# Second and third layernorm of a decoder layer, one batch per step in place of groups of four

**Trace summary.** The page is one execution under the profiler, slowest core; times in us unless marked ns, Lnnn a source line. Parts: engine busy times, 40 slices in busy tenths (PEclk is TensorE's granted clock), DMA queues, the critical chain, the costliest instruction groups (busy, mean ns, idle before and its releaser), DMA issues.

```text
span 259.1 us, 6927 instructions
## 1 busy us (share of the span) xinstructions
PE 202.1 (78%) x2502; PEld 125.8 (49%) x2502; DVE 181.2 (70%) x488; ACT 125.8 (49%) x257; POOL 143.3 (55%) x285
## 2 busy tenths in 40 slices
PE   7798586769878578887878889789978779384791
PEld 2544143646656355564555555556656445151340
DVE  5798737665687466887877786985583897738673
ACT  1215000254666545576675666654576356320562
POOL 6686941987543724766587577421242237802485
PEclk9999959855999959999999999987899999978599
DMA  6546430454025104315604423400000000100001
GB/s 180 140 126 176 105 103 0 107 141 126 5 59 152 45 19 110 92 37 150 181 19 114 123 52 80 125 5 4 1 4 5 4 0 22 40 0 20 22 22 40
DMA packets 23079, 17.85 MB, mean 69 GB/s; under 512 B 3485, under 2 KB 22534, under 8 KB 23046
## 3 DMA queue, kind: packets, MB, share of 16 engines
q1 hardware_dynamic: 22518, 17.15, 24.8%
q10 hardware_dynamic: 528, 0.26, 0.3%
HBM read 3.41 MB, written 1.05 MB: 17 GB/s over the span
## 4 chain that ended last, share of the span: by engine, by line
PE 42%; DVE 30%; POOL 13%; issue 8%; ACT 3%; DMA 2%; POOLq 0%; ACTq 0%; DVEq 0%
DVE smax L964 15%; PE ps_x L624 10%; PE ps_single L590 7%; DVE xh L925 6%; PE ps_pair L531 5%; PE ps_single L567 3%; PE ps_pair L569 3%; PE ps_pair L608 3%; PE ps_pair L472 3%; POOL rstd L1074 2%; POOL two L1131 2%; PE ps_y L672 2%; POOL rest L1110 2%; DVE stats L837 2%; PE ps_pair L548 2%
## 5 line engine op out<-in xcount | busy, mean ns | idle before, releaser
L964 DVE TENSOR_REDUCE smax<-ps_single 128x4 f32<-128x512 f32 x122 | 78.4, 684 | 25.9 <-PE ps_single L590 24.7
L786 ACT ACTIVATE probs<-ps_pair 128x1024 f32<-128x1024 f32 x64 | 65.5, 1024 | 20.7 <-PE ps_pair L608 19.8
L590 PE MATMUL ps_single<-kst,qst 62*128 62x128 bf16 x488 | 26.1, 229 | 20.8 <-DVE smax L964 20.6
L624 PE MATMUL ps_x<-probs,vpad 128*32 128x128 f32 x1024 | 38.0, 294 | 1.6 <-ACT att_t L802 1.6
L590 PEld LDWEIGHTS ps_single<-kst,qst 62*128 62x128 bf16 x488 | 15.8, 98 | 34.0 <-DVE smax L964 26.2
L1170 POOL CAST shift<-smax 128x16 bf16<-128x16 f32 x32 | 6.3, 197 | 45.8 <-DVE smax L964 36.6
L624 PEld LDWEIGHTS ps_x<-probs,vpad 128*32 128x32 f32 x1024 | 28.3, 117 | 6.4 <-ACT probs L786 1.9
L608 PE MATMUL ps_pair<-qst,kst 64*128 64x128 bf16 x512 | 27.4, 230 | 0.0
L925 DVE TENSOR_SCALAR xh<-hid,moments,rstd 128x128 f32<-128x128 f32 x48 | 18.7, 488 | 6.0 <-POOL rstd L1074 6.0
L1131 POOL TENSOR_TENSOR two<-prod 128x256 f32<-128x256 f32 x16 | 11.6, 726 | 20.2 <-ACT prod L768 13.9
L567 PE MATMUL ps_single<-experts_s,vself 128*128 128x512 f32 x32 | 18.6, 665 | 5.2 <-DVE acc L953 5.2
(11 more groups left out here) (134 smaller groups left out, 351.1 us busy)
## 6 DMA issues: line engine op xcount, KB each, us to landing
kst<-part SPq DMA_DIRECT2D x48, 128.0 KB, 2.5
qst<-part SPq DMA_DIRECT2D x48, 128.0 KB, 2.5
qst<-shift_t SPq DMA_DIRECT2D x64, 4.0 KB
out<-hid SPq DMA_DIRECT2D x8, 128.0 KB, 1.8
hid<-in_x SPq DMA_DIRECT2D x1, 768.0 KB, 6.0
experts_s<-in_L_ffn_expert_weights SPq DMA_DIRECT2D x1, 512.0 KB, 4.2
hid<-in_x ACTq DMA_DIRECT2D x1, 256.0 KB, 3.9
constants_s<-in_constants SPq DMA_DIRECT2D x1, 192.0 KB, 3.4
```

Of the source, the lines that this page charges most:

```text
L590: ins = pe.matmul(banks[a][:, N * p:N * p + N], qst[rows, ring, GB * half + p, cols], kst[rows, ring, GB * half + p, cols], start=True, st ...
L624: last = pe.matmul(ps_x[32 * j:32 * j + 32, N * a:N * a + N], vpad[u % 2][:, 4 * a + j, 32 * s:32 * s + 32], probs[u % 2][:, j // 2, a, (2 ...
L786: nc.scalar.activation(probs[u % 2][:, half, :, :, :].rearrange("m a p n -> m (a p n)"), ps[:, :, :].rearrange("m k n -> m (k n)"), ACT.Ex ...
L964: nc.vector.tensor_reduce(smax[u % 2][:, a, GB * half:GB * half + GB], ps[:, :].rearrange("n (p m) -> n p m", p=GB), AX.X, ALU.max).then_i ...
```

**Timings so far.**

- median of three runs: 260.57 us (259.8 to 262.27)
- the profiled execution: 260.87 us, span 259.1 us
- TensorE busy: 202.1 us (78%)
- VectorE busy: 181.2 us (70%)
- GpSimd busy: 143.3 us (55%)
- ScalarE busy: 125.8 us (49%)
- mean granted clock of TensorE: 0.913 of full speed

**Reference program.**

```python
def _layernorm(x, axis=-1, eps=1e-05):
    m = jnp.mean(x, axis=axis, keepdims=True)
    v = jnp.var(x, axis=axis, keepdims=True)
    return (x - m) / jnp.sqrt(v + eps)
...
x = x + _L0_attn_ref(_layernorm(x, axis=-1), ...)            # self-attention with RoPE
x = x + _L0_xattn_ref(_layernorm(x, axis=-1), ctx_1024, ...) # cross-attention, biases, output projection
x = x + _L0_ffn_ref(_layernorm(x, axis=-1), ...)             # router, 8 experts, top 2
```

**Modification.** Moments, root, normalisation, transpose and copy of the CROSS and FFN layernorms leave the tables and become a fixed part of each step. A unit's row follows its self-attention or its cross-attention: moments, root and normalisation in step u+4 (u+5 for a cross-attention unit), transpose and copy one step later. The transpose writes a quarter of `ps_x`, which the weighing also uses, in place of a pair buffer; a copy takes one tile to its own `cross_xt` or to `xt_all`. The queries and logits are still made for four batches at a time.

```diff
-    7: (("context_x", 2), ("xh", CROSS, 0)),
-    8: (("cross_x", 0),),
+    7: (("context_x", 2),),
...
-    24: (("xh", FFN, 0),),
-    25: (("ffn_x", 0),),
     26: (("logits", 0),),
...
-    35: (("moments", FFN, 3), ("root", FFN, 3), ("expert", 6), ("xh", FFN, 3)),
-    36: (("ffn_x", 3), ("expert", 7)),
+    35: (("expert", 6),),
+    36: (("expert", 7),),
...
+        def row_unit(t, late):
+
+            for u in (t - late, t - late - 1):
+                if live(u) and crossing(u) == (u == t - late - 1):
+                    return u
+            return None
...
# TensorE, in step(t), after shifted(t, 0)
+                r = row_unit(t, 5)
+                if r is not None:
+                    pe.wait_ge(xh_done, NG + r + 1)
+                    pe.wait_ge(ot_sb, min(t - 1, U))
+                    need(pe, row_sb, r)
+                    if crossing(t - 4):
+                        pe.wait_ge(att_sb, t - 4 - B + 1)
+                    pe.transpose(ps_x[:, 0:C], xh[r // GB % 2][:, r % GB, :], ident_s).then_inc(row_ps, 1)
...
# ScalarE, after the first exponentials and the copies of shift and att
+            def copy_row(r):
+
+                act.wait_ge(row_ps, r + 1)
+                if r < B:
+                    if r % GB == 0 and r >= 2 * GB:
+                        act.wait_ge(pair_full, pair_at["cross_q", r // GB - 2] + 1)
+                    into = cross_xt[r // GB % 2][:, N * (r % GB):N * (r % GB) + N]
+                else:
+                    into = xt_all[:, r - B, :]
+                nc.scalar.copy(into, ps_x[:, 0:C]).then_inc(row_sb, 1)
...
# VectorE: take_moment(r) before the MID work, normalise(r) after the second maxima
+            def take_moment(r):
+
+                dve.wait_ge(stat_done, B + r + 1)
+                nc.vector.bn_aggr(moments[:, r % B, :], stats[:, r % B, :]).then_inc(moments_done, 1)
+
+            def normalise(r):
+
+                dve.wait_ge(rstd_done, NG + r + 1)
+                if r < 2 * GB:
+                    dve.wait_ge(single_full, single_at["self_x", 2 + r // GB] + 1)
+                else:
+                    dve.wait_ge(row_ps, r - 2 * GB + 1)
+                b = r % B
+                nc.vector.tensor_scalar(xh[r // GB % 2][:, r % GB, :], hid[:, b, :], moments[:, b, 0:1], rstd[:, b:b + 1],
+                                        ALU.subtract, ALU.mult).then_inc(xh_done, 1)
...
# GpSimd, after the self-attention sum and before the shift casts
+            def row_root(r):
+
+                b = r % B
+                pool.wait_ge(moments_done, NG + r + 1)
+                nc.gpsimd.tensor_scalar(rvar[:, b:b + 1], moments[:, b, 1:2], EPS, None, ALU.add).then_inc(rvar_done, 1)
+                pool.wait_ge(rvar_done, NG + r + 1)
+                nc.gpsimd.tensor_tensor(rstd[:, b:b + 1], rvar[:, b:b + 1], minus_half[:, b:b + 1], ALU.pow).then_inc(rstd_done, 1)
```

More of the change, by code:

```diff
@@ L59 @@
     6: (("context_v", 1),),
-    7: (("context_x", 2), ("xh", CROSS, 0)),
-    8: (("cross_x", 0),),
+    7: (("context_x", 2),),
     9: (("cross_q", 0),),
     10: (("context_k", 2),),
-    11: (("xh", CROSS, 1), ("context_v", 2)),
-    12: (("cross_x", 1),),
+    11: (("context_v", 2),),
     13: (("cross_q", 1),),
     14: (("context_x", 3), ("offset", 0)),
-    15: (("xh", CROSS, 2), ("context_k", 3)),
-    16: (("cross_x", 2),),
+    15: (("context_k", 3),),
     17: (("cross_q", 2),),
     18: (("context_v", 3),),
-    19: (("xh", CROSS, 3),),
-    20: (("cross_x", 3),),
     21: (("cross_q", 3),),
-    24: (("xh", FFN, 0),),
-    25: (("ffn_x", 0),),
     26: (("logits", 0),),
-    28: (("xh", FFN, 1),),
-    29: (("ffn_x", 1),),
-    32: (("xh", FFN, 2), ("expert", 0)),
+    32: (("expert", 0),),
     33: (("expert", 2),),
@@ L93 @@
     5: (("move", 7),),
-    6: (("split_a", 8), ("split_b", 8), ("moments", CROSS, 0)),
-    7: (("root", CROSS, 0),),
+    6: (("split_a", 8), ("split_b", 8)),
     8: (("move", 8),),
     9: (("split_a", 9), ("split_b", 9)),
-    10: (("move", 9), ("moments", CROSS, 1)),
-    11: (("root", CROSS, 1), ("split_a", 10), ("split_b", 10)),
+    10: (("move", 9),),
+    11: (("split_a", 10), ("split_b", 10)),
     12: (("move", 10), ("experts_in", 0)),
     13: (("split_a", 11), ("split_b", 11)),
-    14: (("move", 11), ("moments", CROSS, 2)),
-    15: (("root", CROSS, 2), ("split_a", 12), ("split_b", 12)),
+    14: (("move", 11),),
+    15: (("split_a", 12), ("split_b", 12)),
     16: (("move", 12),),
     17: (("split_a", 13), ("split_b", 13)),
-    18: (("move", 13), ("moments", CROSS, 3)),
-    19: (("root", CROSS, 3), ("split_a", 14), ("split_b", 14)),
+    18: (("move", 13),),
+    19: (("split_a", 14), ("split_b", 14)),
     20: (("move", 14),),
@@ L110 @@
     22: (("move", 15),),
[L111 to L114, removed]
     29: (("logits", 1), ("route_max", 0)),
     30: (("route_first", 0),),
-    31: (("moments", FFN, 2), ("route_second", 0), ("route_gates", 0)),
-    32: (("root", FFN, 2), ("ffn_x", 2), ("expert", 1)),
+    31: (("route_second", 0), ("route_gates", 0)),
+    32: (("expert", 1),),
     33: (("logits", 2), ("expert", 3)),
     34: (("expert", 5),),
-    35: (("moments", FFN, 3), ("root", FFN, 3), ("expert", 6), ("xh", FFN, 3)),
-    36: (("ffn_x", 3), ("expert", 7)),
+    35: (("expert", 6),),
+    36: (("expert", 7),),
     37: (("logits", 3), ("route_max", 1)),
@@ L130 @@
 SINGLES = {"self_x": "act", "self_v": "act", "expert": "dve"}
-PAIRS = {"late_v": "act", "more_weights": "act", "self_k": "dve", "self_q": "dve", "cross_x": "act", "cross_q": "act", "context_x": "act", "context_k": "act",
-         "context_v": "act", "offset": "act", "ffn_x": "act", "logits": "act", "expert": "act"}
+PAIRS = {"late_v": "act", "more_weights": "act", "self_k": "dve", "self_q": "dve", "cross_q": "act", "context_x": "act", "context_k": "act",
+         "context_v": "act", "offset": "act", "logits": "act", "expert": "act"}
 SOON = 2
@@ L138 @@
 XT_USES = [w for w in BEFORE if w[0] == "self_x"] + [
-    w for t in range(FIRST, LAST + 1) for table in (MID, LATE) for w in table.get(t, ()) if w[0] in ("cross_x", "context_x")]
-XT_LAST = {"self_x": "self_v", "cross_x": "cross_q", "context_x": "context_v"}
+    w for t in range(FIRST, LAST + 1) for table in (MID, LATE) for w in table.get(t, ()) if w[0] == "context_x"]
+XT_LAST = {"self_x": "self_v", "context_x": "context_v"}
 def ring_places():
@@ L216, in build @@
         xts = [sb(f"xt{q}", [128, TW]) for q in range(2)]
+        cross_xt = [sb(f"cross_xt{q}", [128, TW]) for q in range(2)]
         rope_a = [sb(f"rope_a{q}", [128, TW]) for q in range(4)]
@@ L266, in build @@
         order_done = sem("order_done")
+        row_ps, row_sb = sem("row_ps"), sem("row_sb")
         zero_k, zero_first_q, zero_q = sem("zero_k"), sem("zero_first_q"), sem("zero_q")
@@ L352, in read_x, with rows_before @@
                 read_pair(eng, kind, g)
[L354 to L359, removed]
+        def rows_before(t):
+            return sum(row_unit(s, 5) is not None for s in range(FIRST, t))
+        def row_unit(t, late):
[3 more added lines that the diff above has]
+            return None
         def move_terms(eng, n, k):
@@ L518, in extra @@
                     turn_xh(single(kind, g), SELF, g).then_inc(single_full, 1)
-                elif kind in ("cross_x", "ffn_x"):
-                    turn_xh(pair(kind, g)[:, 0], CROSS if kind == "cross_x" else FFN, g).then_inc(pair_full, 1)
                 elif kind == "context_x":
@@ L541, in extra @@
                 elif kind == "cross_q":
-                    xt = xt_of("cross_x", g)
-                    pe.matmul(pair(kind, g)[:, 0], wt[:, Q2, :], xt[:, :], start=True, stop=True).then_inc(pair_full, 1)
+                    pe.wait_ge(row_sb, GB * g + GB)
+                    pe.matmul(pair(kind, g)[:, 0], wt[:, Q2, :], cross_xt[g % 2][:, :], start=True, stop=True).then_inc(pair_full, 1)
                 elif kind == "context_k":
@@ L558, in extra @@
                 elif kind == "logits":
-                    read_pair(pe, "ffn_x", g)
+                    pe.wait_ge(row_sb, B + GB * g + GB)
                     ps = pair(kind, g)
@@ L618, in weigh @@
                 need(pe, ot_sb, u)
+                need(pe, row_sb, rows_before(u + 2))
                 if crossing(u - 2):
@@ L724, in extra @@
                     copy_x(single(kind, g)[:, :], kind, g).then_inc(single_free["act"], 1)
-                elif kind in ("cross_x", "context_x"):
+                elif kind == "context_x":
                     copy_x(pair(kind, g)[:, 0], kind, g).then_inc(pair_free["act"], 1)
@@ L750, in extra @@
                     nc.scalar.copy(offset[:, :], pair(kind, g)[:, 0, 0:C]).then_inc(pair_free["act"], 1)
-                elif kind == "ffn_x":
-                    nc.scalar.copy(group(xt_all, g).rearrange("c b n -> c (b n)"), pair(kind, g)[:, 0]).then_inc(pair_free["act"], 1)
                 elif kind == "logits":
@@ L802, in step @@
```

(24 more changed lines are left out.)

**After the run.** The edit saved 2.8% of the run time.

The changed kernel took 252.22 us (median of four runs, 251.09 to 252.3) against 260.19 us before: ratio 0.9715, 95% interval 0.9649 to 0.9781, so 8.0 us less. A median here is of all executions of a kernel, and a ratio leaves out those more than 1.5% above the kernel's fastest. The profiled execution spans 250.5 us, 8.6 us less.

The account below looks back on a forecast made before the run. It took attention steps of about 4.6 us, handed to and fro between TensorE and VectorE, to bound the kernel from 60 to 206 us; 260.6 - 9 + 3 + 4 - 2.6 - 1 = 255 us, range 248 to 265.

Parts of the forecast that it names:

- the 9 us of the groups: Attention steps: seven of eight groups of four lie inside, each costs some 2 us, 1.3 us each given back: 9 us.
- the one wait: VectorE's single 2.58 us wait for a GpSimd root that started late after a split goes: 2.6 us less.
- the tail: After attention: one row replaces four, second routing about 2 us sooner, partly lost as the row comes later: 1 us less.
- aggregates: One aggregate, about 0.1 us, ahead of the second maxima in each step: 3 us more over the steps.
- late roots: GpSimd: a root follows each of eight splits ending near the next step's maxima, 0.5 us each: 4 us more.
- A transpose ahead of the second scores: Each attention step: stands where TensorE waited 0.64 us for the maxima, so it should be mostly free.
- a root of one column as dear as one of four: GpSimd: 32 roots of 1.3 us replace eight, VectorE waits for most: about 266 us; slower by over 1% had 0.20.

**Why the prediction was right, and which of its terms were mis-sized.**

**The main cause** of the 8.0 us (260.19 to 252.22 us) is that a GpSimd root no longer held up the second maxima. Before, the root of the first group of the second layernorm stood behind a 3.6 us split on GpSimd, and VectorE had the group's normalisation ahead of the maxima that TensorE needed. So VectorE waited 2.58 us for the root, TensorE 3.18 us for the maxima, and TensorE's clock then fell to half. Steps 8 and 9, where this stood, fell from 13.52 to 8.45 us: 5.1 of the 8.6 us between the two profiled executions. With nothing changed in the kernel before but the place of that one split, behind the root, they took 8.98 us, and the kernel 253.31 us against 259.44, which is 6.1 us. With the third layernorm by rows and the second's groups and the wait put back, they took 13.50 us, and 9.00 us once the split was moved there too. The second cause is the third layernorm by rows (one batch per step), 1.85 us in steps 23 to 29 at full clock. Most of the rest is the clock: 3.0 us in steps 26 and 27, less about 0.8 us in step 31, where the changed kernel's clock fell.

Whole times tell the two apart badly, since they carry the clock. With only the third by rows the kernel took 253.81 us against 259.26 us (5.5 us; by the ratio, 0.9739, 6.8 us), and its quicker executions, 251.87 us, are as quick as the changed kernel although the wait is back in them: in the traced one the end phase took 42.4 us at a granted clock of 0.96, the changed kernel's 46.6 us at 0.82. The third by rows and the moved split together gave 10.1 us (249.12), less than the two gains added, for the half clock in steps 26 and 27 of the kernel before, 3.0 us, is gone with either of them, and can be won only once. Spreading the second layernorm over the steps gave nothing beyond its wait; alone it took 255.99 us, 3.5 us under before, less than the moved split, and that trace has 3 us of lower clock in steps 14 and 18.

**The forecast** was 255 us, 248 to 265, faster. Direction and range held, in part by luck: it took the 9 us of the groups for the main gain, and they were not; the wait gave twice its term; and of the traces' difference 3.0 us, less 0.8 us lost again later, are clock, which was in no term. Its sum was 9 us for groups taken off the chain, 2.6 us for the one wait, 1 us in the tail, less 3 us for aggregates and 4 us for late roots.

- *"1.3 us of each of seven groups is given back: 9 us."* Too much, and this is the term that the sum missed most. For the second layernorm's groups behind the first, nothing was left net: steps 10 to 22 took 60.10 us before and 60.42 after. With the waits for late roots mostly taken out of them (the rows one step later), the same steps took 58.31 us, 1.8 us less than before, 0.6 us for each of the three groups. For the two groups of the third inside steps 22 to 29 it was 1.85 us against groups at full clock (30.79 to 28.94), 0.9 us each. The seventh group, in steps 30 to 33, gave nothing: 19.28 us with groups, 19.45 us with rows where the clock did not fall. In steps 10 to 22 every second step carries a split, and the chain of the changed kernel goes through GpSimd there.
- *"One aggregate in each step costs 3 us."* Not measured by itself. Between 60 and 205 us VectorE's aggregates took 5.0 us in 29 instructions, where those of the groups took 2.7 us in 28; what of it lengthened a step no run shows.
- *"The single 2.58 us wait goes."* Right place, but half the size. Steps 8 and 9 fell from 13.52 to 8.45 us, 5.1 us, since the half clock behind the wait and the normalisation ahead of the maxima went with it; moving only the split brought 4.5 us there, with the normalisation still ahead of the maxima, and 6.1 us in all.
- *"Late roots behind eight splits cost 4 us."* Right in kind. VectorE waited 11.7 us for roots between 60 and 205 us. With the second layernorm's rows normalised one step after their root, the waits fell to 4.6 us, the steps 8 to 22 by 2.7 us, and the kernel took 245.95 us (249.1 us in the traced execution). What they cost the changed kernel is so 2 to 3 us in these steps. The worst place was a step with its own cross-attention sum, with a wait of 1.60 us.
- *"A transpose ahead of the second scores is mostly free."* Mostly: 3.9 us of TensorE's waits for VectorE's normalised row, in six places, where the root was late.
- *"The second routing comes about 2 us sooner, and the tail gives 1 us."* The routing did, where the clock allowed: the last logits were copied out 18.19 us after the last reciprocal in three kernels with the third layernorm by rows, against 20.00 us before; in the changed kernel it was 19.34 us. The end phase took 42.4, 44.0 and 45.5 us with rows at granted clocks of 0.96, 0.91 and 0.86, and 46.4 us at 0.88 and 46.8 us at 0.85 with groups. By the neighbours that is about 1.3 us in favour of rows, an estimate. The changed kernel's own profile has 0.82 there and 46.6 us, so nothing is seen of it in its time.
- *The way to the slower side, a root of one column as dear as one of four,* did not come: 0.57 us against 1.04. GpSimd's load rose by 14.4 us, and it still ended up as a quarter of the chain.

The clock's part was in no term. In the profile of before, steps 26 and 27 took 12.58 us, and 9.62 us in two kernels with the same instructions there (the moved split alone, and the second layernorm alone by rows). Of the 4.8 us between before and after in steps 23 to 29, 3.0 us are this; in steps 30 to 33 the changed kernel lost 0.8 us in its turn. Whether the long wait at step 8 also brought about that later fall stays open: the kernel with the third layernorm by rows kept the wait and had no fall there, but its steps differ. How busy TensorE was just before does not tell it either: from 170 to 174 us of the kernel before, where the fall begins at 173 us, it was busy 2.90 of 4 us, and with only the split moved it was busy 2.90 of 4 us in the same place, 165 to 169 us, and no fall came. What part of the 3 us between the changed kernel (252.22) and the moved split with the third by rows (249.12) is the clock stays open too; their intervals overlap, and up to step 22 their traces are within 0.5 us of each other. Of the 4.0 us between the two traces 3.4 us lie behind step 29, where the clock of the changed kernel was lower (0.82 against 0.91 in the end phase).

**What to carry to other kernels.**

Before a group of work is cut up, look at the one place where it waits: exchanging two neighbours in one engine's order can hold most of the gain, here 4.5 of the 5.1 us in steps 8 and 9. When work is spread into every step, give each link of its chain a step of its own, so that no engine waits in the same step for the one that hands over to it; here that took the kernel from 252.22 to 245.95 us. Compare step by step between traces, and set steps with the same instructions but another clock aside before a cause is named.

**What the hardware showed that was not expected.**

**VectorE's normalisation is held up by some of GpSimd's work.** The fp32 normalisation of one batch, from SBUF to SBUF, takes 0.34 us. In the kernel with the groups behind the maxima those that began beside a 128x512 subtraction of GpSimd (1.16 us) took 1.31 us, and four of them 3.75 us. A group took 1.11 us in the kernel before where GpSimd was nearly idle, and 1.12 us, from 12.79 us, beside a GpSimd power of 1.04 us:

```profile
12.79 1.12 DVE L925 TENSOR_SCALAR xh<-hid,moments,rstd 128x128 f32<-128x128 f32 x4 [0.31 <-POOL rstd L1074]
...
13.04 1.04 POOL L1074 TENSOR_TENSOR rstd<-rvar,minus_half 128x4 f32<-128x4 f32 x1
...
208.46 1.11 DVE L925 TENSOR_SCALAR xh<-hid,moments,rstd 128x128 f32<-128x128 f32 x4
```

The Trainium skill, page "GPSIMD Engine Reference", section "1. Specifications", says that GpSimd's SBUF interfaces are shared with VectorE, with contention when VectorE's instruction is in a 2-port performance mode or has two SBUF inputs. The trace agrees that the two contend, with 1.31 us against 0.34 us; which of the two conditions the normalisation meets no run here shows. The rows of the changed kernel escape it in the attention steps, at 0.34 to 0.35 us each: what GpSimd did beside them was small, 0.20 to 0.24 us for 128x16. Three in the end phase, beside the experts' sums of 128x256 (0.72 us), took 0.74 us each.

**The clock fell after a stretch in which TensorE was half idle, and the bill came later.** From 87 to 90 us of the kernel before TensorE was busy 1.62 of 3 us, at full clock; in the next two windows the granted clock is 0.66 and 0.50, the latter being 1.2 GHz, and in the one behind them it is back at 0.99:

```profile
87.00:90.00 3.00, 1.62 (x43) 1.07 (x41) 0.79 (x3) 1.78 (x3) 2.52 (x5) 1.00 0.01 3
90.00:94.00 4.00, 2.02 (x23) 1.36 (x25) 3.40 (x8) 1.12 (x2) 0.64 (x3) 0.66 0.01 4
94.00:98.00 4.00, 4.00 (x56) 2.79 (x54) 1.78 (x4) 1.62 (x4) 0.87 (x3) 0.50 0.26 66
98.00:102.00 4.00, 3.28 (x56) 1.93 (x55) 3.23 (x7) 2.15 (x5) 1.08 (x4) 0.99 0.52 139
```

TensorE is busy 4.00 of 4 us from 94 to 98 us, so it sets the step, and step 9 takes 5.87 us against 4.28 us with the split moved. The Trainium skill, page "TensorE: Matmul & The Clock Gate", section "What's actually happening", puts it as "the default state is throttled, and activity releases the throttle"; the trace agrees, with 0.50 after the half idle stretch and 0.99 after the one of 4.00 of 4 us.

**A GpSimd power is paid partly by the column:** 1.04 us for 128x4 and 0.57 us for 128x1, so 32 of one column cost 18.2 us where eight of four took about 8.3.
